# A fused block on one core: the first chunk normalised, turned and projected before the other loads are worked on

## The chip, the cores and the metric

The kernel runs on one core of a Trainium2 chip. The metric is the device time of one execution in microseconds (us); less is better. A core has five engines that run their own instruction queues side by side and meet at semaphores: TensorE (PE, with its weight loads shown apart as PEld), VectorE (DVE), ScalarE (ACT), GpSimd (POOL) and SyncE (SP, which here only issues transfers). Each queue is worked off in order.

## The reference, cut to what matters

x has 2 x 1024 tokens of 128 channels. Four blocks follow, each on the layer norm of its input, with a residual: a gated convolution block, a feed-forward block, attention with 16 heads, and the feed-forward block again. The change lies in the opening of the first one:

```python
h = _rmsnorm(x, norm_w)               # x is here already layer-normed
h = _linear(h, in_w, in_b)
gate, val = (h[..., :DI], h[..., DI:])
gate = jax.nn.sigmoid(gate)
a = _dwconv(val, dwa_k, dwa_b, 1, 2)
...
b = _dwconv(val, sym_k, sym_b, K_SYM // 2, K_SYM // 2)
b = jax.nn.silu(b)
...
y = _linear(y, fuse_w, fuse_b)
y = gate * y
y = _linear(y, out_w, out_b)
```

## The kernel before

The 2048 tokens are 16 tiles of 128, and four chunks (0 to 3) of four tiles; chunks 0 and 1 are the first batch, 2 and 3 the second. Everything is in float32. There is no scheduler: the program text of each engine is the order, and every wait is written out.

The opening goes like this. SP loads x chunks 0 and 1, then the weights hb, ha and fuse, then x chunks 2 and 3. DVE takes statistics of a chunk (`x_stats`, L807), aggregates them for a batch (`x_vars`, L815 to L819), and ACT takes the square roots for a batch (`first_std`, L545). With these DVE forms the coefficients (`x_coefs`, L826 and L827) and normalises a chunk into `h` (`x_norm`, four instructions of L833; the last of a chunk counts up `xn_ready`). In the code before, the statistics of chunk 2 stand between the variances and the coefficients of the first batch.

PE turns weights and tokens with an identity: `in_n` (L1101), `hb_n` and `ha_n` (L1107, together `hh`), `fu_n` (L1112), the tiles of `h` (helper `turn`, L1120; one chunk is four turns), and a table of bias vectors `vec_n` (L1203). ACT copies each result from PSUM to SBUF: `ev` (L535) makes `in_T`, `hh_T`, `fu_T` and `vcol`, `turn_copy` (L530) makes `hT`. The in projection is the helper `wide` (L1133): one product of 128 x 128 weights with the 512 tokens of a chunk, which the trace shows as two matmuls. A batch has eight of them in the order of `IN_ORDER`; the first four give `val` (L557 on ACT), the last four `gate` (L554, a sigmoid). Every eviction needs a bias out of `vcol`. Between the fourth `val` and the first `gate` ACT takes the square roots of the second batch, and then loads the sigmoid's table.

PSUM has eight banks. `wide` goes around banks 2 to 5; turned tokens use banks 0 and 1; before the change `hh` and `fu` are turned into banks 2 and 3, so the first `wide` waits until `fu_T` is copied (`setup_ev` at 3).

After the second batch's projections come the convolutions on DVE and PE, the folded weights, the first feed-forward block, attention (16 half quads of 8 steps; scores at L1338 and L1356, exponentials on ACT at L739, values at L1389, row maxima on DVE at L995), and the second feed-forward block.

Of the kernel before, what the change touches and what calls it, by code (L numbers as in the profile page):

```python
# [21 lines left out]
P = 128  # L22
B, L, D = 2, 1024, 128
NT = B * L // P
BT = L // P
CH = 512
NCH = B * L // CH
TC = CH // P
DI = 2 * D
KC = DI // P  # L30
# [90 lines left out]
NVEC = SYM_X + 4  # L121
ROW_B = 2 * P + KC * DS

TURN_MIX, TURN_F1, TURN_QKV, TURN_F2 = (NCH * i for i in range(4))
TOK_MIX, TOK_F1, TOK_V, TOK_AO, TOK_F2 = [0, 1, 2, 3], [4, 5, 6, 7], [8, 9, 10, 11], [12, 13, 14, 15], [16, 17, 18, 19]
VAR0 = (0, 2, 2 + NCH, 2 + 2 * NCH)
WIDE_IN = 0
IN_ORDER = [(0, 2), (0, 3), (1, 2), (1, 3), (0, 0), (0, 1), (1, 0), (1, 1)]
# [20 lines left out]
def build(nc, ins, out):  # L149
# [3 lines left out]
    with ctx:  # L153
        def sb(name, shape, dt=F32):
            return ctx.enter_context(nc.sbuf_tensor(name, shape, dt))

        def sem(name):
            return ctx.enter_context(nc.semaphore(name))
# [5 lines left out]
        fu_n = sb("fu_n", [P, KC, DI])  # L164
# [14 lines left out]
        vec_n = sb("vec_n", [NVEC, P])  # L179
# [4 lines left out]
        ident = sb("ident", [P, P])  # L184
        vcol = sb("vcol", [P, NVEC])
        in_T = sb("in_T", [P, 4, D])
        hh_T = sb("hh_T", [P, 4, P])
        fu_T = sb("fu_T", [P, 2, DI])
# [28 lines left out]
        hT = sb("hT", [P, B * L])  # L217
# [33 lines left out]
        at = 4 * DI + 4 * P  # L251
# [9 lines left out]
        def bank(i):  # L261
            return ps[i // 2][:, i % 2 * CH:(i % 2 + 1) * CH]
# [10 lines left out]
        s_w_in, s_w_taps, s_w_mix, s_vec = sem("s_w_in"), sem("s_w_taps"), sem("s_w_mix"), sem("s_vec")  # L273
# [7 lines left out]
        setup_mm, setup_ev, tern_ready, ua_ready = sem("setup_mm"), sem("setup_ev"), sem("tern_ready"), sem("ua_ready")  # L281
# [5 lines left out]
        turn_mm, turned = sem("turn_mm"), sem("turned")  # L287
# [226 lines left out]
        def _(act):  # L514
# [12 lines left out]
            def turn_copy(i):  # L527
                c = i % NCH
                act.wait_ge(turn_mm, i + 1)
                act.activation(hT[:, c * CH:(c + 1) * CH], bank(i % 2), ACT.Copy).then_inc(turned, 1)  # L530

            def ev(k, dst, src, func=ACT.Copy, **kw):

                act.wait_ge(setup_mm, k)
                act.activation(dst, src, func, **kw).then_inc(setup_ev, 1)  # L535

            def flat(w):
                return w[:, :, :].rearrange("p m o -> p (m o)")
# [21 lines left out]
            first_std(0)  # L560
            act.wait_ge(s_norm, 16)
            ev(1, flat(in_T), bank(1), ACT.Identity, scale=norm_col[:, 0:1])
            ev(2, flat(hh_T), bank(2))
            ev(3, flat(fu_T), bank(3))
            turn_copy(TURN_MIX)
            turn_copy(TURN_MIX + 1)
            ev(4, vcol[:, :], bank(7)[:, 0:NVEC])
            act.wait_ge(setup_ev, 4)
# [189 lines left out]
        def _(dve):  # L758
# [44 lines left out]
            def x_stats(c):  # L803

                dve.wait_ge(s_x[c], 16)
                for i in range(TC * c, TC * (c + 1)):
                    dve.bn_stats(st[:, 0, i, :], x[:, i, :]).then_inc(dve_step, 1)  # L807
                steps[0] += TC

            def x_vars(b):  # L810

                lo, hi = BT * b, BT * (b + 1)
                dve.wait_ge(dve_step, steps[0])
                for i in range(lo, hi):
                    dve.bn_aggr(mv[:, 0, i, :], st[:, 0, i, :]).then_inc(dve_step, 1)  # L815
                steps[0] += BT
                dve.wait_ge(dve_step, steps[0])
                settled(dve.tensor_scalar(small[:, 0, 0, lo:hi], mv[:, 0, lo:hi, 1], EPS_LN, None, ALU.add))
                dve.scalar_tensor_tensor(out=small[:, 0, 1, lo:hi], in0=small[:, 0, 0, lo:hi], scalar=EPS_RMS,  # L819
                                         in1=mv[:, 0, lo:hi, 1], op0=ALU.mult, op1=ALU.add).then_inc(var_ready, 1)  # L820
# [9 lines left out]
            def x_norm(c):  # L830

                for i in range(TC * c, TC * (c + 1)):
                    ins = dve.tensor_scalar(h[:, i, :], x[:, i, :], small[:, 0, 5, i:i + 1],  # L833
                                            small[:, 0, 7, i:i + 1], ALU.mult, ALU.add)
                ins.then_inc(xn_ready, 1)
# [1 line left out]
            x_stats(0)  # L837
            x_stats(1)
            x_vars(0)
            x_stats(2)  # L840
            x_coefs(0)
            x_norm(0)
            x_norm(1)
            x_stats(3)
            x_vars(1)
            dve.wait_ge(ident_ready, 1)
# [218 lines left out]
            for u in range(AMONG, NU):  # L1065
                n, at = divmod(u, 2 * HT)
# [29 lines left out]
        def _(pe):  # L1096
# [3 lines left out]
            for m in range(4):  # L1100
                mm = pe.transpose(bank(1)[:, m * P:(m + 1) * P], in_n[:, m, :], ident[:, :])  # L1101
            mm.then_inc(setup_mm, 1)
            pe.wait_ge(s_w_fold, 16 * 3)
            for i, src in enumerate((hb_n, ha_n)):
                for k in range(KC):
                    at = (2 * i + k) * P
                    mm = pe.transpose(bank(2)[:, at:at + P], src[:, k * P:(k + 1) * P], ident[:, :])  # L1107
            mm.then_inc(setup_mm, 1)
            for a in range(2):
                for o in range(KC):  # L1110
                    at = a * DI + o * P
                    mm = pe.transpose(bank(3)[:, at:at + P], fu_n[:, o, a * P:(a + 1) * P], ident[:, :])  # L1112
            mm.then_inc(setup_mm, 1)

            def turn(i, src):

                if i >= 2:
                    pe.wait_ge(turned, i - 1)
                for t in range(TC):
                    mm = pe.transpose(bank(i % 2)[:, t * P:(t + 1) * P], src(t), ident[:, :])  # L1120
                mm.then_inc(turn_mm, 1)

            def turn_h(f, i):
                c = i % NCH
                pe.wait_ge(xn_ready, f * NCH + c + 1)
                turn(i, lambda t: h[:, TC * c + t, :])

            def wide(i, pairs):

                if i >= 4:  # L1130
                    pe.wait_ge(wide_read, i - 3)
                for k, (w, a) in enumerate(pairs):
                    mm = pe.matmul(bank(2 + i % 4), w, a, start=(k == 0), stop=(k == len(pairs) - 1))  # L1133
                mm.then_inc(wide_mm, 1)
# [58 lines left out]
                            mm.then_inc(wide_mm, 1)  # L1193


            for b in range(B):
                for q in range(2):
                    if (b, q) == (0, 1):
                        pe.wait_ge(setup_ev, 1)
                    turn_h(0, TURN_MIX + 2 * b + q)  # L1200
                if b == 0:
                    pe.wait_ge(s_vec, 16 * 11)
                    pe.transpose(bank(7)[:, 0:NVEC], vec_n[:, :], ident[0:NVEC, 0:NVEC]).then_inc(setup_mm, 1)  # L1203
                    pe.wait_ge(setup_ev, 3)
                for at, (q, m) in enumerate(IN_ORDER):
                    c = 2 * b + q
                    pe.wait_ge(turned, TURN_MIX + c + 1)
                    wide(WIDE_IN + b * len(IN_ORDER) + at, [(in_T[:, m, :], hT[:, c * CH:(c + 1) * CH])])
            pe.wait_ge(turned, TURN_MIX + NCH)
            pe.wait_ge(wide_read, WIDE_IN + 8 + 4)  # L1210
            pe.wait_ge(diag_ready, 1)
# [6 lines left out]
            for k in range(KC):  # L1218
                pe.transpose(bank(4)[:, k * P:(k + 1) * P], ow_n[:, k * P:(k + 1) * P], ident[:, :])
                at = 2 * P + k * DS  # L1220
# [12 lines left out]
            for k in range(KC):  # L1233
                mm = pe.matmul(bank(3)[:, DI:DI + DS], hh_T[:, KC + k, :], ob_T[:, DI + k * DS:DI + (k + 1) * DS],
                               start=(k == 0), stop=(k == KC - 1))
            mm.then_inc(setup_mm, 1)
            for k in range(KC):
                mm = pe.matmul(bank(4)[0:DS, 0:1], a_n[:, k, :], vcol[:, DWA_B + k:DWA_B + k + 1],
                               start=(k == 0), stop=(k == KC - 1))
            mm.then_inc(setup_mm, 1)  # L1240
            for k in range(KC):
                mm = pe.matmul(bank(4)[:, 1:2], hh_T[:, k, :], vcol[:, PW_B + k:PW_B + k + 1],
                               start=(k == 0), stop=(k == KC - 1))
# [3 lines left out]
            for m in range(KH):  # L1247
                mm = pe.transpose(bank(5)[0:RANK, m * P:(m + 1) * P], u_n[:, m, :], ident[:, :])
# [4 lines left out]
            for k in range(KC):  # L1253
                mm = pe.matmul(bank(5)[:, k:k + 1], bm_n[:, k * P:(k + 1) * P], v1[:, :], start=True, stop=True)
# [4 lines left out]
            for r in range(4):  # L1259
                mm = pe.matmul(bank(r // 2)[:, r % 2 * DI:(r % 2 + 1) * DI], xy_x[:, r, :, :].rearrange("p c i -> p (c i)"),  # L1260
                               fu_T[:, 1, :], start=True, stop=True)
            mm.then_inc(setup_mm, 1)
            pe.wait_ge(setup_ev, 13)
            for k in range(KC):
                mm = pe.matmul(bank(7)[:, 0:1], hh_T[:, KC + k, :], v2[:, k:k + 1],
                               start=(k == 0), stop=(k == KC - 1))
# [4 lines left out]
            for o in range(KC):  # L1271
                pe.matmul(bank(7)[:, 4 + o:5 + o], fu_T[:, 0, o * P:(o + 1) * P], v3[:, :], start=True, stop=False)
                mm = pe.matmul(bank(7)[:, 4 + o:5 + o], fu_T[:, 1, o * P:(o + 1) * P], w1[:, :], start=False, stop=True)
# [6 lines left out]
            for m in range(KH):  # L1280
                mm = pe.transpose(bank(2)[:, m * P:(m + 1) * P], tern_pr[:, m * P:(m + 1) * P], ident[:, :])
# [3 lines left out]
            for m in range(KH):  # L1285
                mm = pe.matmul(bank(3)[:, m * P:(m + 1) * P], tern_fc[:, m, :], ident[:, :], start=False,
                               stop=(m == KH - 1))
            mm.then_inc(setup_mm, 1)
            for c in range(NCH):
                b, q = divmod(c, 2)  # L1290
# [235 lines left out]
```

## Time and profile before

| | us |
|---|---|
| median of 3 runs | 531.9 (531.49 to 533.49) |
| the profiled execution's own time | 531.72 |
| its span, first to last instruction | 529.9 |

| engine | busy us | share |
|---|---|---|
| PE | 496.9 | 94% |
| DVE | 438.9 | 83% |
| ACT | 358.1 | 68% |
| POOL | 70.2 | 13% |

The page gives each engine's busy time, and the chain that ended last, followed back from the last instruction: that chain is PE for 82%, DVE for 8% and ACT for 5% of the span. A timeline row gives start, duration and work; in brackets stands how long the engine was idle before it, and what ended that. The mean granted clock of TensorE is 0.977 of full speed in the records; the records of the clock begin only at its first change, so the opening is read from the spacing of the rows.

### The profile page before, as it was taken

How to read it: one execution, taken by the hardware profiler on the slowest of the kernel's cores; microseconds unless marked ns; L12 is line 12 of the kernel's file. 1: busy time of each engine (PE TensorE's matmuls, PEld its weight loads, DVE VectorE, ACT ScalarE, POOL GpSimd, SP SyncE). 2: the span in 40 equal slices, each digit the busy share in tenths (PEclk: the TensorE clock that was granted, in tenths of full speed). 3: DMA queues.
4: the chain of work that ended last, by engine and by line, in shares of the span. 5: the costliest groups of instructions: out<-in, count | busy, mean ns of one | idle time of the engine just before them, and what ended most of it. 6: DMA issues, size and time to landing. Idle time of an engine off the chain costs nothing.

```text
span 529.9 us, 10281 instructions
## 1 busy us (share of the span) xinstructions
PE 496.9 (94%) x4118; PEld 226.8 (43%) x4118; DVE 438.9 (83%) x654; ACT 358.1 (68%) x691; POOL 70.2 (13%) x89
## 2 busy tenths in 40 slices
PE   3999999999799999999999999999999999998797
PEld 2454556756333333333333333333333333332476
DVE  4599349948898999999999999999999999921953
ACT  2645314364107888888888888888888888888431
POOL 4199940000010001001001000000000000000000
PEclk9999999999857999999999999999999999999999
DMA  8100000053410202002002001001100000000001
GB/s 212 39 2 2 1 9 1 1 183 109 156 30 1 63 22 80 2 2 77 7 1 68 17 1 54 31 1 38 46 2 2 2 2 3 1 1 2 0 21 60
DMA packets 14109, 17.96 MB, mean 34 GB/s; under 512 B 3599, under 2 KB 10174, under 8 KB 13550
## 3 DMA queue, kind: packets, MB, share of 16 engines
q1 hardware_dynamic: 13036, 16.58, 10.5%
q0 software_dynamic: 240, 0.46, 0.4%
q8 instruction: 32, 0.52, 0.4%
q10 hardware_dynamic: 786, 0.27, 0.2%
q14 instruction: 15, 0.12, 0.1%
HBM read 11.70 MB, written 5.24 MB: 32 GB/s over the span
## 4 chain that ended last, share of the span: by engine, by line
PE 82%; DVE 8%; ACT 5%; DMA 2%; SPq 1%; issue 1%; ACTq 0%; DVEq 0%
PE ps L1338 31%; PE ps L1389 26%; PE ps L1133 6%; PE ps L1143 6%; DVE mx L995 4%; PE ps L1154 2%; ACT gate L739 2%; PE ps L1356 2%; PE ps L1179 1%; PE ps L1165 1%; PE ps L1190 1%; PE ps L1120 1%; DMA x<-in_L_attn_a_x 1%; PE ps L1314 1%; ACT acc L739 1%
## 5 line engine op out<-in xcount | busy, mean ns | idle before, releaser
L995 DVE TENSOR_REDUCE mx<-ps 128x1 f32<-128x1024 f32 x256 | 312.7, 1224 | 15.0 <-PE ps L1338 12.7
L1338 PE MATMUL ps<-kt,qt 62*128 62x512 f32 x512 | 194.2, 462 | 7.3 <-DVE mx L995 4.4
L1356 PE MATMUL ps<-qt,kt 64*128 64x512 f32 x512 | 183.9, 451 | 0.8 <-ACT gate L739 0.7
L739 ACT ACTIVATE acc<-ps 128x512 f32<-128x512 f32 x256 | 138.4, 602 | 26.0 <-PE ps L1356 20.9
L739 ACT ACTIVATE gate<-ps 128x512 f32<-128x512 f32 x256 | 138.2, 602 | 15.8 <-PE ps L1356 12.8
L1338 PEld LDWEIGHTS ps<-kt,qt 62*128 62x128 f32 x512 | 79.6, 192 | 109.6 <-DVE mx L995 79.8
L1389 PE MATMUL ps<-gate,val 128*32 128x256 f32 (+1 forms) x976 | 81.0, 404 | 3.8 <-ACT gate L739 3.8
L1389 PE MATMUL ps<-acc,val 128*32 128x256 f32 (+1 forms) x976 | 80.5, 402 | 0.9 <-ACT acc L739 0.9
L1356 PEld LDWEIGHTS ps<-qt,kt 64*128 64x128 f32 x512 | 75.6, 186 | 12.4 <-ACT gate L739 6.4
L498 POOL TENSOR_TENSOR nm_s<-nm,nm_s 16x128 f32<-16x128 f32 x16 | 7.6, 476 | 265.4 <-ACT nm L717 265.4
L1389 PEld LDWEIGHTS ps<-gate,val 128*32 128x32 f32 x976 | 19.3, 108 | 47.1 <-ACT gate L739 23.5
L1389 PEld LDWEIGHTS ps<-acc,val 128*32 128x32 f32 x976 | 19.2, 108 | 45.5 <-ACT acc L739 24.1
L1143 PEld LDWEIGHTS ps<-wp_T,acc 128*128 128x128 f32 x256 | 29.5, 192 | 2.4 <-issue 2.2
L1133 PE MATMUL ps<-hT,fc_T 128*128 128x512 f32 x64 | 29.5, 595 | 0.7 <-issue 0.7
L1143 PE MATMUL ps<-wp_T,acc 128*128 128x128 f32 x256 | 29.6, 275 | 0.0
L904 DVE TENSOR_TENSOR x<-ps,x 128x512 f32<-128x512 f32 x12 | 8.3, 690 | 25.3 <-PE ps L1143 25.1
L457 POOL TENSOR_SCALAR xr<-x,xr_c,small 128x128 f32<-128x128 f32 x16 | 26.7, 1680 | 11.8 <-DVE small L856 11.8
L651 ACT ACTIVATE gate<-ps 128x512 f32<-128x512 f32 x28 | 16.5, 597 | 10.9 <-PE ps L1133 9.8
L880 DVE SCALAR_TENSOR_TENSOR acc<-val,ksym,acc 128x512 f32<-128x512 f32 x32 | 21.6, 748 | 0.0
L951 DVE TENSOR_TENSOR acc<-gate 128x512 f32<-128x512 f32 x28 | 18.2, 685 | 3.1 <-ACT gate L651 3.0
L530 ACT ACTIVATE hT<-ps 128x512 f32<-128x512 f32 x16 | 9.4, 597 | 13.8 <-PE ps L1120 13.8
L492 POOL COPY val<-us 128x256 f32<-128x256 f32 x8 | 3.1, 400 | 112.6 <-DVE us L969 66.3
(182 smaller groups left out, 370.5 us busy)
## 6 DMA issues: line engine op xcount, KB each, us to landing
qt<-q_scr SPq DMA_DIRECT2D x64, 64.0 KB
kt<-k_scr SPq DMA_DIRECT2D x32, 128.0 KB
x<-in_L_attn_a_x SPq DMA_DIRECT2D x4, 256.0 KB, 5.4
q_scr<-attn SPq DMA_DIRECT2D x4, 256.0 KB, 2.2
k_scr<-attn SPq DMA_DIRECT2D x4, 256.0 KB, 2.4
q_scr<-gate SPq DMA_DIRECT2D x4, 256.0 KB, 2.1
k_scr<-gate SPq DMA_DIRECT2D x4, 256.0 KB, 2.3
qt<-nm_s SPq DMA_DIRECT2D x64, 4.0 KB
```

The lines of the kernel that those rows point to most:

```text
L457: pool.tensor_scalar(xr[:, i, :], x[:, i, :], xr_c[:, i:i + 1], small[:, 0, 6, i:i + 1], ALU.mult, ALU.add).then_inc(xr_step, 1)
L651: act.activation(relu[:, n % NR, :], bank(2 + i % 4), ACT.Relu).then_inc(wide_read, 1)
L739: act.activation(pexp[step % NPB][:, j, :], bank(e_bank(slot)), ACT.Exp, scale=SCALE).then_inc(e_read, 1)
L880: ins = dve.scalar_tensor_tensor(out=dst, in0=src, scalar=ksym[:, k, j:j + 1], in1=dst, op0=ALU.mult, op1=ALU.add)
L951: dve.tensor_tensor(r2_buf[:, c % 2, m, :], r, r, ALU.mult).then_inc(sq_ready, 1)
L995: dve.tensor_reduce(mx[:, item % 2, at:at + 1], pair(lo), AX.X, ALU.max).then_inc(m_read, 1)
L1133: mm = pe.matmul(bank(2 + i % 4), w, a, start=(k == 0), stop=(k == len(pairs) - 1))
L1143: mm = pe.matmul(bank(6 + i % 2)[:, t * P:(t + 1) * P], a, w, start=(k == 0), stop=(k == len(group) - 1))
L1154: mm = pe.matmul(bank(CONV_BANKS[r])[QD * c:QD * (c + 1), :], diag[rows, j, :], val[rows, b, KC - 1, q * CH + j:q * CH + j + CH], start=(j ...
L1338: mm = pe.matmul(bank(m_banks(M_UNIT[u])[keys]), qt[r][rows, half, jj, c * P:(c + 1) * P], kt[r][rows, jj, keys, :], start=True, stop=True)
L1356: pe.matmul(bank(e_bank(slot)), kt[r][rows, jj, s // TC, s % TC * P:(s % TC + 1) * P], qt[r][rows, half, jj, :], start=True, stop=True).th ...
L1389: mm = pe.matmul(bank(O_BANK)[VW * j:VW * (j + 1), cols], v4[n % NV][:, s, j, lo:lo + VW], pexp[step % NPB][:, j, cols], start=first and l ...
```

## The change

Three engines get another order in the opening; no arithmetic is added or left out. On DVE the statistics of chunk 2 go behind the normalisation of chunks 0 and 1. On PE the turns of the fuse weights go behind those of chunk 0; the first projection follows, then chunk 1's turns, the second projection, the bias table and the other six. On ACT the copy of chunk 0 goes ahead of that of the fuse weights. `hh` is turned into bank 6 and `fu` into bank 7, and the first projection waits for `in_T` alone (`setup_ev` at 1). The wait for `fu_T` now stands at the bias table, which uses bank 7 too.

```diff
@@ ACT
             ev(1, flat(in_T), bank(1), ACT.Identity, scale=norm_col[:, 0:1])
-            ev(2, flat(hh_T), bank(2))
-            ev(3, flat(fu_T), bank(3))
+            ev(2, flat(hh_T), bank(6))
             turn_copy(TURN_MIX)
+            ev(3, flat(fu_T), bank(7))
             turn_copy(TURN_MIX + 1)
@@ DVE
             x_vars(0)
-            x_stats(2)
             x_coefs(0)
             x_norm(0)
             x_norm(1)
+            x_stats(2)
             x_stats(3)
@@ PE, the turns of fu_n taken out behind those of hb_n and ha_n (now bank 6)
-            for b in range(B):
-                for q in range(2):
-                    if (b, q) == (0, 1):
-                        pe.wait_ge(setup_ev, 1)
-                    turn_h(0, TURN_MIX + 2 * b + q)
-                if b == 0:
-                    pe.wait_ge(s_vec, 16 * 11)
-                    pe.transpose(bank(7)[:, 0:NVEC], vec_n[:, :], ident[0:NVEC, 0:NVEC]).then_inc(setup_mm, 1)
-                    pe.wait_ge(setup_ev, 3)
-                for at, (q, m) in enumerate(IN_ORDER):
-                    c = 2 * b + q
-                    pe.wait_ge(turned, TURN_MIX + c + 1)
-                    wide(WIDE_IN + b * len(IN_ORDER) + at, [(in_T[:, m, :], hT[:, c * CH:(c + 1) * CH])])
+            def in_wide(b, at):
+                q, m = IN_ORDER[at]
+                c = 2 * b + q
+                pe.wait_ge(turned, TURN_MIX + c + 1)
+                wide(WIDE_IN + b * len(IN_ORDER) + at, [(in_T[:, m, :], hT[:, c * CH:(c + 1) * CH])])
+
+            turn_h(0, TURN_MIX)
+            for a in range(2):
+                for o in range(KC):
+                    at = a * DI + o * P
+                    mm = pe.transpose(bank(7)[:, at:at + P], fu_n[:, o, a * P:(a + 1) * P], ident[:, :])
+            mm.then_inc(setup_mm, 1)
+            pe.wait_ge(setup_ev, 1)
+            in_wide(0, 0)
+            turn_h(0, TURN_MIX + 1)
+            in_wide(0, 1)
+            pe.wait_ge(s_vec, 16 * 11)
+            pe.wait_ge(setup_ev, 3)
+            pe.transpose(bank(7)[:, 0:NVEC], vec_n[:, :], ident[0:NVEC, 0:NVEC]).then_inc(setup_mm, 1)
+            for at in range(2, len(IN_ORDER)):
+                in_wide(0, at)
+            turn_h(0, TURN_MIX + 2)
+            turn_h(0, TURN_MIX + 3)
+            for at in range(len(IN_ORDER)):
+                in_wide(1, at)
```

PE's row from the turned input weights to the second batch's projections, in the kernel before (`ps` is PSUM; L1120 turns tokens, L1133 is the in projection, an x counts instructions in a row):

```order
L1101 MATMUL ps<-ident,in_n 128x128 x4
L1107 MATMUL ps<-ident,hb_n 128x128 x2
L1107 MATMUL ps<-ident,ha_n 128x128 x2
L1112 MATMUL ps<-ident,fu_n 128x128 x4
L1120 MATMUL ps<-ident,h 128x128 x8
L1203 MATMUL ps<-ident,vec_n 128x21
L1133 MATMUL ps<-hT,in_T 128x512 x8
L1120 MATMUL ps<-ident,h 128x128 x8
L1133 MATMUL ps<-hT,in_T 128x512 x8
```

The same stretch of PE after the change (other line numbers: L1114 is the turn of tokens, L1200 that of the fuse weights, L1127 the projection, L1208 the bias table):

```order
L1101 MATMUL ps<-ident,in_n 128x128 x4
L1107 MATMUL ps<-ident,hb_n 128x128 x2
L1107 MATMUL ps<-ident,ha_n 128x128 x2
L1114 MATMUL ps<-ident,h 128x128 x4
L1200 MATMUL ps<-ident,fu_n 128x128 x4
L1127 MATMUL ps<-hT,in_T 128x512
L1114 MATMUL ps<-ident,h 128x128 x4
L1127 MATMUL ps<-hT,in_T 128x512
L1208 MATMUL ps<-ident,vec_n 128x21
L1127 MATMUL ps<-hT,in_T 128x512 x6
L1114 MATMUL ps<-ident,h 128x128 x8
L1127 MATMUL ps<-hT,in_T 128x512 x8
```

Chunk 0's turns moved ahead of the fuse weights' turns, and the first two projections moved ahead of the bias table; chunk 1's turns stand between those two.

On DVE the difference lies around the first batch's coefficients (`st` statistics, `mv` their aggregate, `small` the roots and coefficients):

```order
 L819 SCALAR_TENSOR_TENSOR small<-small,mv 128x8 [waits dve_step]
-L807 BN_STATS st<-x 128x6 [waits s_x2]
-L807 BN_STATS st<-x 128x6 x3
 L826 RECIPROCAL small<-small 128x2x8 [waits std_ready]
 L827 SCALAR_TENSOR_TENSOR small<-mv,small 128x8 [waits dve_step]
 L833 TENSOR_SCALAR h<-x,small 128x128 [waits dve_step]
 L833 TENSOR_SCALAR h<-x,small 128x128 x7
+L807 BN_STATS st<-x 128x6 [waits s_x2]
+L807 BN_STATS st<-x 128x6 x3
```

The four instructions that wait for the load of chunk 2 moved behind the eight that write `h`.

## Rows read from the trace of the kernel before

**Rows 1.** Chain of work that ended last, opening: start us, us, what.

```profile
3.31 6.45 DMA x<-in_L_attn_a_x
...
11.04 1.12 DVE h L833 x4
...
25.50 7.13 PE ps L1133 x16
```

**Rows 2.** Timeline of DVE: start us, us, work [idle before <-what ended it].

```profile
7.50 0.17 DVE L819 SCALAR_TENSOR_TENSOR small<-small,mv 128x8 f32<-128x8 f32 x1
9.78 0.87 DVE L807 BATCH_NORM_STATS2 st<-x 128x6 f32<-128x128 f32 x4 [2.12 <-DMA x<-in_L_attn_a_x]
10.57 0.23 DVE L826 RECIPROCAL small<-small 128x16 f32<-128x16 f32 x1
...
11.04 2.14 DVE L833 TENSOR_SCALAR h<-x,small 128x128 f32<-128x128 f32 x8
...
14.88 0.17 DVE L819 SCALAR_TENSOR_TENSOR small<-small,mv 128x8 f32<-128x8 f32 x1
...
21.25 0.25 DVE L826 RECIPROCAL small<-small 128x16 f32<-128x16 f32 x1 [5.43 <-ACT small L545]
```

**Rows 3.** Timeline of PE, opening; durations run to the last result.

```profile
8.90 0.69 PE L1107 MATMUL ps<-ident,hb_n 128*128 128x128 f32 x2 [2.81 <-DMA fu_n<-in_L_attn_a_fuse_w]
9.39 0.63 PE L1107 MATMUL ps<-ident,ha_n 128*128 128x128 f32 x2
9.81 1.06 PE L1112 MATMUL ps<-ident,fu_n 128*128 128x128 f32 x4
12.21 2.20 PE L1120 MATMUL ps<-ident,h 128*128 128x128 f32 x8 [1.34 <-DVE h L833]
...
14.57 9.26 PE L1133 MATMUL ps<-hT,in_T 128*128 128x512 f32 x16
```

**Rows 4.** Timeline of ACT, opening.

```profile
7.93 0.22 ACT L545 ACTIVATE small<-small 128x16 f32<-128x16 f32 x1
8.05 0.67 ACT L535 ACTIVATE in_T<-ps,norm_col 128x512 f32<-128x512 f32 x1
...
13.37 0.60 ACT L530 ACTIVATE hT<-ps 128x512 f32<-128x512 f32 x1 [1.86 <-PE ps L1120]
...
20.43 0.69 ACT L557 ACTIVATE val<-ps,vcol 128x512 f32<-128x512 f32 x1 [0.17 <-PE ps L1133]
21.02 0.21 ACT L545 ACTIVATE small<-small 128x16 f32<-128x16 f32 x1
```

**Rows 5.** Timeline of PE's weight loads; each wide is two.

```profile
15.58 0.34 PEld L1133 LDWEIGHTS ps<-hT,in_T 128*128 128x128 f32 x1 [0.52 <-ACT hT L530]
...
17.29 0.34 PEld L1133 LDWEIGHTS ps<-hT,in_T 128*128 128x128 f32 x1 [0.52 <-issue]
...
18.94 0.19 PEld L1133 LDWEIGHTS ps<-hT,in_T 128*128 128x128 f32 x1 [0.46 <-issue]
19.37 0.19 PEld L1133 LDWEIGHTS ps<-hT,in_T 128*128 128x128 f32 x1 [0.24 <-issue]
```

**Rows 6.** Stretches by engine: busy us (x instructions), PEclk is the granted clock.

```profile
core 0: us, PE busy (x) PEld busy (x) DVE busy (x) ACT busy (x) POOL busy (x), PEclk, DMA share, GB/s
...
17.00:30.00 13.00, 12.20 (x33) 5.62 (x32) 8.67 (x28) 10.03 (x16) 5.84 (x4) 1.00 0.00 0
...
142.00:158.00 16.00, 14.58 (x26) 6.41 (x27) 14.70 (x14) 0.42 (x2) 1.67 (x2) 0.50 0.21 54
158.00:166.00 8.00, 7.17 (x34) 2.89 (x33) 5.81 (x6) 5.08 (x9) 0.00 (x0) 0.52 0.01 2
```

**Rows 7.** Chain of work that ended last, attention's first steps.

```profile
161.71 0.79 PE ps L1356
...
163.47 1.01 PE ps L1389 x8
...
165.64 0.58 PE ps L1389 x8
```

More of the change, by code:

```diff
@@ L1106, in _ @@
                     at = (2 * i + k) * P
[L1107 to L1112, printed above, removed]
+                    mm = pe.transpose(bank(6)[:, at:at + P], src[:, k * P:(k + 1) * P], ident[:, :])
             mm.then_inc(setup_mm, 1)
```

## The prediction

> **What bounds the kernel now.** I read the page first: PE is busy 94% of the span and the chain that ended last is PE for 82% of it, so a change in the first 25 us counts only as far as it starts PE's long unbroken work earlier. Then the chain of the opening stretch: it comes out of the load of x chunk 2, goes through DVE's statistics of that chunk (9.78) although nothing that PE needs next depends on them, through the reciprocal, four tiles of h, PE's turns at 12.21 and the in projections from 14.57, then over ACT (fourth val, square root, table load, four gates, hT) to the second batch's projections at 25.50 [rows 1 to 4]. From there PE runs without a long break. So the time of interest is the start of that second block, 25.50, and every link up to it.
>
> The engines' timelines show the slack. DVE is done with the variances of chunks 0 and 1 at 7.67 and idles 2.12 us for the load of chunk 2, while the roots that it wants are there at 8.15 (ACT 7.93 + 0.22) [rows 2, 4]. PE idles 2.81 us for the fuse weights' load until 8.90, works until 10.87 and idles 1.34 us for h at 12.21 [rows 3]. PE's weight loads tell the clock [rows 5]: two halves of a wide take 1.71 us between 15.58 and 17.29 (0.85 each, 1.2 GHz), and one half 0.43 from 18.94 on (2.4 GHz); the two halves before 18.94 take 1.65, so the rise lies just ahead, at about 18.9. Later the granted clock is 0.50 from 142 to 158 and 0.52 from 158 to 166 [rows 6]: at full clock for the last 0.3 us, it rose near 165.6.
>
> **Roots before chunk 2.** Statistics of chunk 2 go behind `x_norm(1)`. The reciprocal then starts at 8.18 instead of 10.57 (before the second batch it started 0.02 after its root [rows 2, 4]). From its start to h's is 0.47, four tiles take 1.12 [rows 1], eight 2.14 [rows 2]: chunk 0 is normalised at 9.77 (12.16 before), chunk 1 at 10.79. The moved statistics follow at 10.79, their load having landed by 9.76 [rows 1]; the variances of chunks 2 and 3 end at 10.79 + 0.87 + (15.05 - 13.18) = 13.5 instead of 15.05 (13.18 is the end of the eight tiles [rows 2]). Their reader, the second square root, starts only behind the fourth val (21.02) [rows 4]; so moving them costs nothing, and would cost only if the fourth val came before 13.5.
>
> **PE's new sequence.** Turned hb and ha are set by the load: 8.90 to 9.81 [rows 3]. Chunk 0's turns can now start at 9.86, hardly waiting. Four turns take 0.85 at the low clock (two take 0.42, 9.39 to 9.81) and are complete 1.06 after the start [rows 3]: PE is free at 10.71, the result stands at 10.92, ACT's copy of 0.60 [rows 4] ends at 11.56. Turned fuse weights fill just that gap: 10.71 to 11.56, the same four turns as before, only later; their copy to fu_T (11.8 to 12.4) no longer stands ahead of hT, and its first reader on PE is the vec turn. In the order there are no more instructions than before. The other PSUM banks cost nothing by themselves: hb/ha/fuse no longer sit in the banks that the first projections write, which is what lets `wide` start without waiting for fu_T. The added wait for in_T is met at 8.72 [rows 4].
>
> First wide: starts 11.61, needs 1.87 at the low clock (1.01 for the first half, 14.57 to 15.58, and 0.85 [rows 5]) to 13.5; turns of chunk 1, 0.85, to 14.3; second wide, 1.71, to 16.0; the vec turn with its waits breaks PE for about 0.4 (before, the eight turns were complete at 14.41, so issued by about 14.2, and the wide starts at 14.57 [rows 3]), to 16.4; third wide to 18.1, the fourth behind it. vcol is then ready at about 16.8, so ACT takes the first val near 16.8 and the second 0.6 to 0.7 behind; the vals wait for PE as before [rows 4].
>
> **The clock decides the size.** Without a rise before 20.1, the fourth wide would be issued at 19.8 and the fourth val start at 20.09, against 20.43. With the rise at 18.88 the fourth wide has 0.96 of slow work left, which becomes 0.48; it is complete at 19.53 and the fourth val starts at 19.57: gain 0.86. From the fourth val, 20.43, to the second block, 25.50, is a chain of ACT's work (val, root, table load, four gates, hT) that stays 5.07 long [rows 1, 4]: PE's turns for it would be complete near 23.4, ACT is free near 24.0. So 25.50 becomes 24.64, DVE's coefficients and convolution hang on the same square root, and POOL's residuals on DVE; all move together.
>
> Where is the rise? The trace has two. Before 18.9 PE had turned from 12.21 on, and run wides from 14.57: 6.7 or 4.3 us. Before 165.6 the attention matmuls ran from 161.71, behind a wait for ACT [rows 7]: 3.9 us. The nearest pair is 4.3 and 3.9, counted from the matmuls, not from the turns. In the new order the wides run from 11.6 with turns of 0.85 in between, and from 14.3 with only the vec break: 15.9 to 18.6 by 4.3, and 20.7 if counted from behind the vec break. I take the middle count, 18.6 to 18.9, because the break of 0.4 is no longer than what preceded the wides at 14.57. Bounds: at 15.9 the gain is 2.1 (second wide done at 15.9, first val 16.6, then three of ACT's steps of 0.59, 20.43 to 21.02 [rows 4]: 18.37); at 20.7 it is 0.34.
>
> I read the Trainium skill on this: "TensorE: Matmul & The Clock Gate", section "Part 4: PE-mode transpose", says that the full clock does not engage for transposes. By it the rise stays near 18.9 and the sum is a gain of 0.9; without it, by the earlier rises worked out as rival (a), it would be about 2.8. The stretch from 12.21 to 18.9 alone contradicts neither. The same page's section "Part 1: The HAM clock gate (the "warmup" mystery)" says that the number of slow matmuls differs from run to run; the four times shown (531.49 to 533.49, and 531.72) do scatter, but no row here says by what.
>
> **Sum.** The profiled execution took 531.72, with a span of 529.9 and 1.8 around it; the median of the runs is 531.9. 531.72 - 0.86 = 530.9, and taken from the median 531.0. I forecast 530.9.
>
> **Does anything give it back?** Loads: DMA is idle from 17 to 30, with a share of 0.00 [rows 6], so no later stage waits for a fixed arrival. The rise near 165.6 need not move with the work. A half step of attention takes 2.17 at the low clock (163.47 to 165.64), and the eight matmuls that begin it 1.01 there and 0.58 at the high one [rows 7], so one slow half step more or less is up to 0.9 either way (2.17 x 0.43 / 1.01). This belongs to the range.
>
> **Rivals.** (a) Turns count as work for the clock. Then PE's unbroken row begins at 8.90, and the rise lies between 8.90 + 4.3 = 13.2 and 8.90 + 6.7 = 15.6. At 13.2: first wide to 13.35, turns to 13.8, second wide to 14.65, vcol near 15.2, and from there ACT is the bound, first val 15.24, fourth 17.01, gain 3.4. At 15.6 the second wide ends at 15.8, first val 16.5, fourth 18.3, gain 2.1. So 528.3 to 529.6, middle 528.9. For it: PE no longer idles from 10.87 to 12.21, and turns and wides follow each other without a gap until 16.0. Against it: the comparison of the two rises above. (b) The broken-up row delays the rise. Wide, turns, wide, vec, where before eight wides stood in one piece: if the clock rises only behind all of it, wides five to eight also run slowly. They start at 19.84 and cost 0.85 more each. From a rise at about 21.7 on, PE's turns for the second batch come after ACT is free and the gain is gone; with no rise at all until they are through, they end at 26.7, the turned chunk is copied at 28.4 and the second block starts about 2.9 late: 534.6. Against it: from 16.4 on PE has nothing to wait for, and 4.3 behind that is 20.7. (c) The change does nothing, since hb/ha/fuse land later than h is ready: the load sets PE's start at 8.90, chunk 0 is ready at 9.77; only a load 2.4 us later would make the old order just as good: 531.7. The row shows the load as just in balance.
>
> **Chances.** Forecast 0.58 (529.6 to 531.5 by its bounds of 2.1 and 0.34, with a half step about it), (a) 0.33, (b) 0.05, (c) 0.04. 0.5% is 2.66 us, about what a measurement of this kernel can tell from no change. Faster than that: most of (a), and a little of the forecast where the half step adds: 0.30. Slower: (b) at its end: 0.05. Within: 0.65. The range, 528.2 to 532.0, leaves out the far end of (a), and (b).
>
> **What would show it.** Reciprocal at about 8.2, chunk 0's turns at 9.9 behind ha without a wait, the first wide at 11.6: these show the moved work right. The spacing of the wides' weight loads, 0.85 or 0.43, gives the rise: near 18.9 for the forecast, at 13 to 16 for (a), past 21 for (b). The second block's start against 25.50 is the gain; if the total moves by something else, the stretch at the low clock around 142 to 166 is where to look. A wait of PE for xn_ready at 9.8, or of the vec turn for fu_T, would prove the new sequence wrong.

## The result and the profile after

The changed kernel takes 530.41 us in the median of its runs, the kernel before 531.92 in the runs beside them (531.9 at first). The ratio is 0.9966 with a 95% interval of 0.9949 to 0.9982: 1.0 to 2.7 us faster, 1.8 in the middle (the medians differ by 1.5). That is less than 0.5%. One of the nine runs of the changed kernel took 1453.83 and, as a slow one, stands outside the ratio. The forecast was 530.9, a gain of 0.9. The time came out near it; the way there did not.

The profiled execution took 530.41 with a span of 528.6; before it was 531.72 and 529.9, so this pair differs by 1.3. Its chain of work in the opening (start us, us, what) answers to [rows 1]:

```profile
1.24 4.92 DMA x<-in_L_attn_a_x
...
8.18 0.23 ACT small L545
...
8.43 0.27 DVE small L826
...
8.92 1.13 DVE h L833 x4
...
10.09 1.12 PE ps L1114 x4
11.21 0.85 PE ps L1200 x4
12.06 1.97 PE ps L1127 x2
14.04 0.85 PE ps L1114 x4
14.89 0.97 PE ps L1127 x2
15.86 0.18 PE ps L1208
...
16.06 0.20 ACT vcol L535
...
16.29 2.43 ACT val L557 x4
...
23.10 7.13 PE ps L1127 x16
```

The load of chunk 2 and its statistics are gone from the chain. It starts at chunk 1's load, which landed at 6.16, some 0.5 later than what let DVE go on at 5.7 before; so h is ready at 10.05 and not 9.77. PE waits 0.28 for it, by its timeline:

```profile
10.09 1.12 PE L1114 MATMUL ps<-ident,h 128*128 128x128 f32 x4 [0.28 <-DVE h L833]
```

From there PE works without a gap until the second batch's tokens are turned, at 22.25. The second block of projections starts at 23.10, against 25.50 [rows 1]: the opening is 2.40 shorter.

The clock can be read in the same rows: chunk 0's turns take 1.12 to their last result, the fuse weights' follow 0.85 later, the first wide (one product of the in projection) takes 1.97, chunk 1's turns 0.85, but the second wide takes only 0.97. It rose within that wide, near 15, where [rows 5] put it at 18.9. Ahead of it PE had run only turns and the first wide, which began 3 us earlier. And the four vals stand back to back for 2.43, behind vcol: there ACT is the bound, which it was not before [rows 4].

Then a part is lost again. The same instruction of ACT in the two traces is 2.39 us earlier after the change up to 123, 2.20 from 124 on (PE waits 1.22 instead of 1.03 for the first k), 2.11 at the start of attention, and 1.38 behind 167. The chain there answers to [rows 7]:

```profile
159.60 0.79 PE ps L1362
...
161.37 1.01 PE ps L1395 x8
...
163.53 1.01 PE ps L1395 x8
...
165.50 0.58 PE ps L1395 x8
...
166.74 0.57 PE ps L1395 x8
```

Two half steps start with 1.01 here, at 161.37 and 163.53, and one did before [rows 7]. The clock came back near 165.6 before the change and near 165.2 after it, while the work stood about three quarters of a slow half step further on. That costs 0.73 of the 2.40.

### The profile page after: what moved, and what is told of

The parts are those of the page before. It is cut to its first block, busy times and chain, and to the rows that moved or that the text cites. A ratio compares the mean times of both kernels' runs of the same rounds, so it can differ in the third digit from the quotient of the medians.

```text
span 528.6 us, 10281 instructions
## 1 busy us (share of the span) xinstructions
PE 498.6 (94%) x4118; PEld 228.3 (43%) x4118; DVE 438.3 (83%) x654; ACT 358.3 (68%) x691; POOL 70.2 (13%) x89
## 2 busy tenths in 40 slices
DMA packets 14110, 17.96 MB, mean 34 GB/s; under 512 B 3600, under 2 KB 10175, under 8 KB 13551
## 4 chain that ended last, share of the span: by engine, by line
PE 82%; DVE 8%; ACT 5%; DMA 2%; issue 1%; SPq 1%; ACTq 0%; DVEq 0%
PE ps L1344 31%; PE ps L1395 26%; PE ps L1137 6%; PE ps L1127 6%; DVE mx L995 4%; PE ps L1148 2%; ACT gate L739 2%; PE ps L1362 2%; PE ps L1173 1%; PE ps L1159 1%; PE ps L1184 1%; PE ps L1114 1%; PE ps L1320 1%; ACT acc L739 1%; DMA x<-in_L_attn_a_x 1%
## 5 line engine op out<-in xcount | busy, mean ns | idle before, releaser
L1127 PE MATMUL ps<-hT,fc_T 128*128 128x512 f32 x64 | 29.8, 600 | 0.7 <-issue 0.7
L893 DVE SCALAR_TENSOR_TENSOR gate<-ps,cb,gate 128x512 f32<-128x512 f32 x8 | 5.5, 744 | 16.0 <-ACT cb L626 11.2
```

## Experiments

Each time stands beside runs of the kernel before on the same chip (medians 531.6 to 531.7).

**Which half of the change.** e1 has DVE's lines only:

```diff
             x_vars(0)
-            x_stats(2)
             x_coefs(0)
             x_norm(0)
             x_norm(1)
+            x_stats(2)
             x_stats(3)
```

> Only DVE's half of the change: the statistics of chunk 2 behind the first normalisation; PE, ACT and the PSUM banks as in the kernel before. Theory: what the change gives comes from h being ready at 9.8 instead of 12.2, which closes PE's idle time, lets the clock rise at 12.5 to 16 instead of 18.9, and the new order on PE adds little. Then PE goes from the fuse weights' turns straight to both chunks' turns, the first projection starts near 12.8, the fourth val near 17.3 to 18.5, the second block of projections at 22.4 to 23.6 (25.50 before, 23.10 after the whole change), and the total is within 0.5 us of the changed kernel: 529.8 to 530.9. Rival: the order on PE and ACT is what does it (the copy of fu_T ahead of hT, eight turns in one piece and the wait for fu_T hold the first projection back): second block not before 24.5, total 531 to 532.

Measured: 529.51, ratio 0.9961 (0.9942 to 0.9981); the second block starts at 21.69. Its chain:

```profile
9.63 0.85 PE ps L1112 x4
10.48 1.71 PE ps L1120 x8
12.19 0.22 PE ps L1203
12.41 4.19 PE ps L1133 x8
...
16.62 0.69 ACT val L557
...
21.69 7.13 PE ps L1133 x16
```

Fuse turns, eight turns, bias table and wides stand in one piece, and four wides are through at 16.6. In the median DVE's half alone comes out no worse than the whole change. Its opening even beat the expected 22.4, and its total the expected 529.8.

e2 has the other half: the changed kernel with DVE's lines put back.

> Only PE's and ACT's half of the change with the other PSUM banks; DVE takes the statistics of chunk 2 first, as in the kernel before, so h of chunk 0 is ready at 12.2. Theory: PE then idles from 9.8 to 12.2, since the fuse weights' turns now stand behind chunk 0's; first projection near 14.0, clock rise not before 15.5, second block at 24.8 to 26.0, total 531.3 to 532.5, no gain. Rival (the order on PE is what counts): second block at 23.1 to 24.0, total 529.8 to 530.9.

Measured: 531.5, ratio 1.0000 (0.9986 to 1.0013), second block at 23.96 in its profile. The total is the theory's. The opening of this one profile lies in the rival's range: chunk 2 had landed at 8.86 there (9.76 in rows 1), and the clock rose at about 15.5; but the kernel before reaches 23.54 in one of its own profiles (the table below). Without DVE's half, the order on PE, the other banks and the lifted wait for fu_T are worth nothing that can be measured.

**Do turns count for the clock?** e5 changes no order at all. It adds six turns to the kernel before, in PE's idle time ahead of h:

```diff
             mm.then_inc(setup_mm, 1)
+            for i in range(6):
+                pe.transpose(bank(7)[:, 0:P], hb_n[:, 0:P], ident[:, :])
```

> The kernel before, with six more turns of 128 x 128 (of hb, into an unused bank, read by nobody) behind the fuse weights' turns, in the 1.34 us in which PE waits for h; everything else stays. Theory 1, turns count for the clock: PE then works without a gap from 8.9 on, the clock rises between 12.3 and 15.7 instead of 18.9, though no matmul starts earlier, and the second block of projections starts at 22.6 to 24.0 instead of 25.50; total 529.0 to 530.5. Theory 2 (the one behind the prediction: only matmuls count): rise between 17.5 and 21, second block at 25.0 to 25.7, total 531.2 to 532.5.

Measured: 530.09, ratio 0.9956 (0.9942 to 0.9970). PE's timeline:

```profile
8.85 0.69 PE L1107 MATMUL ps<-ident,hb_n 128*128 128x128 f32 x2 [2.81 <-DMA fu_n<-in_L_attn_a_fuse_w]
...
10.62 1.36 PE L1115 MATMUL ps<-ident,hb_n 128*128 128x128 f32 x6
12.21 0.66 PE L1122 MATMUL ps<-ident,h 128*128 128x128 f32 x4 [0.23 <-DVE h L833]
...
14.04 6.28 PE L1135 MATMUL ps<-hT,in_T 128*128 128x512 f32 x14
```

Four turns of h take 0.66 instead of 1.06 to 1.12: the clock was up by 12.21, though nothing but turns had run since 8.85 and the first matmul came at 14.04. Theory 1 holds, a little earlier even than its 12.3. The wides then run at the full clock from the start, and the second block begins at 22.85, though h is turned from 12.21 on as before:

```profile
22.85 4.56 PE ps L1135 x10
```

Here the Trainium skill and the measurement differ: "TensorE: Matmul & The Clock Gate", section "Part 4: PE-mode transpose", says that the full clock does not engage for transposes. In this kernel's float32 turns it does, and the measurement decides. Whether these turns run in the mode that the page means, no view here shows.

**Where the opening's gain goes.** e3 fills PE's gaps at the start of attention in the kernel before, e4 does the same in the changed one:

```diff
             v(3)
             pe.wait_ge(turned, TURN_QKV + NCH)
+            for i in range(2):
+                pe.matmul(bank(1), att_T[:, 0, :], hT[:, 0:CH], start=True, stop=True)
...
                 unit(u)
+                pe.matmul(bank(1)[:, 0:2 * P], att_T[:, 0, :], hT[:, 0:2 * P], start=True, stop=True)
```

> The kernel before, with idle PE time in the start of attention filled: two products of 512 columns into a free PSUM bank at 137, while PE waits for the last q, k and v, and one of 256 columns behind each of the sixteen score units that follow; nobody reads them. Theory: the fall of the clock near 142 comes from the gaps of PE there and goes away; the scores keep DVE's pace (1.22 us each), and the first attention steps at 161.7 to 166 run at the full clock: 2 to 3 us less, 529 to 530. Rival (the slow stretch is hidden behind DVE and ACT, or the fall has another cause): same time, 531.5 to 532.5, or the granted clock still 0.50 there.

> The changed kernel with the same filling of PE at the start of attention. Theory: the change gains 2.4 us in the opening and gives back 1.0 us in the first attention steps, because the clock rises at about 165 in both kernels while the work is ahead by 2.3 us in the changed one. Without the low clock there, nothing is given back: 2.2 to 2.5 us faster than the kernel before with the same filling, at 526.5 to 527.7. Rival (the loss near 165 has another cause, a transfer or an engine that does not move with the opening): only 1.0 to 1.6 us faster than the kernel before with the filling.

Measured: e3 531.71, ratio 1.0001 (0.9983 to 1.0018); e4 530.2, ratio 0.9974 (0.9951 to 0.9997). Neither theory was met; the times are those of the two rivals (531.5 to 532.5; 1.0 to 1.6 faster than e3, measured 1.5). e3 shows what happened. Two stretches of it, then its chain:

```profile
core 0: us, PE busy (x) PEld busy (x) DVE busy (x) ACT busy (x) POOL busy (x), PEclk, DMA share, GB/s
138.00:160.00 22.00, 22.00 (x70) 10.03 (x70) 19.93 (x18) 0.42 (x2) 2.41 (x4) 1.00 0.25 80
162.00:168.00 6.00, 5.72 (x30) 2.46 (x30) 3.58 (x3) 3.78 (x9) 0.00 (x0) 0.50 0.01 3
```

```profile
157.22 0.66 PE ps L1338 x2
157.88 0.63 PE ps L1456 x2
158.51 0.66 PE ps L1338 x2
...
160.33 1.28 ACT L739
...
162.28 0.79 PE ps L1356
...
164.05 1.02 PE ps L1389 x8
...
166.21 1.01 PE ps L1389 x8
```

The filling kept the clock up from 138 to 160, and that saved nothing there: a score unit (two matmuls of L1338, then a row maximum on DVE) with its filling (L1456) takes 0.66 + 0.63 = 1.29, and PE is busy all 22.00 us. In the kernel before two units take 2.53 at the low clock (DVE is busy with their two maxima for 2.36 of it), 1.27 each:

```profile
142.13 1.23 PE ps L1338 x2
143.38 1.24 DVE mx L995
144.66 1.23 PE ps L1338 x2
```

So the filling took what the full clock gave, and e3 does not show what the low clock alone costs in the units. DVE idles 0.17 of each 2.53 there; an estimate from that is a cost of at most 1.4 us in the sixteen units. Then PE waits 1.29 while ACT loads the exponential's table, the clock falls at about 161.8, and now it is low in the very steps that PE bounds: the last gap ahead of these steps decides. The two kernels could not be told apart by this pair; and e4's profile (534.74) has a further low stretch, from 122.9 to 129.7, behind a wait of PE for the first k.

e6 and e7 close that gap too, with one exponential of 128 values while ACT is idle:

```diff
+            act.activation(w1[:, :], norm_col[:, :], ACT.Exp)
             negate(0)
```

> The kernel before with the filling of e3, and one exponential of 128 values on ACT behind the last q and k, so that the table of the exponential is loaded while ACT is idle near 140 and not between the first scores and the first weights of attention (1.28 us at 159.8, when PE waits). Theory: in e3 the clock fell at 161.8 because of this one gap of PE, and the low clock costs time in the attention steps alone; with the gap closed the clock stays up from 19 to the end of attention, and the first steps at 161 to 166 run at the full clock: 528.0 to 529.7. Rival: the table load was hidden, or the clock falls all the same: 531 to 532.

> The changed kernel with the same filling and the same early table load as e6. Theory: the part of the opening's gain that the change gives back (2.4 us at 104, 1.4 us behind 167 in the two profiles) goes to the clock's rise near 165, which stays where it is; with no low clock there the gain of the opening is kept: 2.0 to 2.6 us faster than e6. Rival (something else that does not move with the opening, as the landing of q and k at 124): 1.0 to 1.7 us faster than e6.

> The kernel before, with the early load of the exponential's table alone (as in e6), without any filling of PE. Theory: 1.28 us of table load leave the path at 160, and PE's gap there closes; the low clock from 142 on stays, since PE's gaps at 137 to 142 are untouched, and the first steps still run at the low clock until the rise near 163 to 165. So about half of e6's gain: 529.8 to 530.8. Rival 1: the load is all of e6's gain, 528.3 to 529.3. Rival 2: the load was hidden behind the shift's transfer, 531.3 to 532.

Measured: e6 528.7, ratio 0.9950 (0.9935 to 0.9965). The half steps of e6 run at 1.23 from the first on:

```profile
160.81 0.57 PE ps L1390 x8
...
162.04 0.57 PE ps L1390 x8
...
163.27 0.57 PE ps L1390 x8
```

e10, the early table load alone: 531.27, ratio 0.9990 (0.9979 to 1.0001), under the expected half and next to its second rival. Its steps begin earlier than before (163.47 in rows 7) but three of the half steps are slow instead of one:

```profile
161.76 1.01 PE ps L1390 x8
...
163.92 1.01 PE ps L1390 x8
...
166.08 1.01 PE ps L1390 x8
...
167.76 0.57 PE ps L1390 x8
```

Neither the filling (e3, nothing) nor the load (e10, 0.4 us) is worth much alone; together they give 2.9 (1.9 to 3.5). Each removes one cause of the same slow steps and leaves the other.

e7: 527.99, ratio 0.9945 (0.9926 to 0.9965), only 0.7 faster than e6 in the medians and so short of both expectations. Its eight runs fall in two groups: five from 527.1 to 528.4, and three from 530.3 to 530.4 with a mean granted clock of 0.990 to 0.993, which is a further stretch at the low clock. e6 had two late ones as well, at 530.1 and 530.8, but with a granted clock of 0.999, so without such a stretch; the scatter of the opening (next table) would be enough for them. In the two profiles, 528.49 and 527.10, neither has a low stretch between the opening and the end of attention. There the second blocks start at 23.54 and 22.25, 1.29 apart, and the totals are 1.39 apart: without slow steps nothing is given back in this pair. That much bears the theory out. Its size was wrong, because the opening's gain is not always 2.4, as the next table shows.

**The opening differs from execution to execution.** e3, e6 and e10 have the opening of the kernel before, e4 and e7 that of the changed one; so there are four and three profiles of the same code (the rise is read, as in [rows 5], from where the spacing of PE's rows halves):

| opening as | profile of | chunk 2 landed | clock rose at about | second block starts |
|---|---|---|---|---|
| before | kernel before | 9.76 | 18.9 | 25.50 |
| before | e3 | 9.40 | 18.5 | 25.11 |
| before | e10 | 9.27 | 16.8 | 24.23 |
| before | e6 | 9.09 | 15.6 | 23.54 |
| changed | changed kernel | (not on the chain) | 15.0 | 23.10 |
| changed | e4 | (not on the chain) | 13.6 | 22.64 |
| changed | e7 | (not on the chain) | 13.4 | 22.25 |

The means are 24.6 and 22.7: the change is worth about 1.9 in the opening, and the pair of profiles compared above is the one with the latest of the old openings. That agrees with the 1.8 of the timed runs, which are known only to lie between 1.0 and 2.7.

The loss of 1.1 in that pair belongs to the profile of the kernel before at least as much as to the change. Against it e1's lead falls from 3.81 to 2.88 in the same way, e2's from 1.54 to 0.48, e5's from 2.65 to 1.54 and e9's from 2.48 to 1.4 (the same instructions of ACT, behind the opening and near the end). From 136 to 167 the granted clock is 0.61 in that profile and 0.56 in the changed kernel's, e1's, e2's, e5's and e9's; its mean of 0.977 came in 5 of the 65 runs of the kernel before beside the experiments. So it had the latest rise in the opening and an unusually short low stretch in attention, and its total is an ordinary one. Whether anything is given back over many executions, the runs do not tell.

**Does the bias table hold the changed kernel back?** e9 turns it behind the first projection instead of the second:

```diff
             in_wide(0, 0)
-            turn_h(0, TURN_MIX + 1)
-            in_wide(0, 1)
             pe.wait_ge(s_vec, 16 * 11)
             pe.wait_ge(setup_ev, 3)
             pe.transpose(bank(7)[:, 0:NVEC], vec_n[:, :], ident[0:NVEC, 0:NVEC]).then_inc(setup_mm, 1)
+            turn_h(0, TURN_MIX + 1)
+            in_wide(0, 1)
```

(with the copy to vcol ahead of chunk 1's hT on ACT)

> The changed kernel with the bias table turned right behind the first projection (and copied to vcol ahead of chunk 1's hT), instead of behind the second one. In the profile of the changed kernel vcol came at 16.06, the first val at 16.29, and then the four vals stood back to back for 2.43 us: ACT was the bound there, while in e1 vcol was ready at about 12.6 and the vals waited for PE. Theory: the place of the bias table is why the whole change is no faster than DVE's half alone; with the table early, vcol is ready near 14.3, the vals wait for PE again (no four in one piece), the fourth val starts 0.3 to 0.8 us earlier for the same rise of the clock, the total is 529.4 to 530.2. Rival: the vals are late because PE is, and nothing changes: four vals back to back, the fourth at 17.5 to 18.0, 530.4.

Measured: 530.07, ratio 0.9966 (0.9954 to 0.9978). ACT's timeline:

```profile
14.24 0.19 ACT L535 ACTIVATE vcol<-ps 128x21 f32<-128x21 f32 x1 [1.59 <-PE ps L1206]
...
15.78 2.01 ACT L557 ACTIVATE val<-ps,vcol 128x512 f32<-128x512 f32 x3
17.96 0.69 ACT L557 ACTIVATE val<-ps,vcol 128x512 f32<-128x512 f32 x1 [0.17 <-PE ps L1127]
```

vcol is 1.8 earlier and the last val waits for PE again, but the fourth val starts at 17.96, against about 18.0 in the changed kernel, with the rise of the clock within 0.2 of it. The total lies in the theory's range, but the fourth val is no earlier: PE's pieces behind each other set its time, and not the place of the table, so the reason that the theory gave falls. Why DVE's half alone came out as well as the whole change is thus not settled beyond this: in e1's profile the clock rose at about 13.5, 1.5 earlier than in the changed kernel's, and PE had no break. With medians 0.9 apart and overlapping intervals the two are not told apart.

**A faster version.** e8 takes DVE's half, the fillings and the table load of e6, and turns the identity 24 times while PE waits for the first loads:

```diff
             pe.wait_ge(ident_ready, 1)
+            for i in range(14):
+                pe.transpose(bank(0)[:, 0:P], ident[:, :], ident[:, :])
             pe.wait_ge(s_w_in, 16)
...
+            for i in range(10):
+                pe.transpose(bank(0)[:, 0:P], ident[:, :], ident[:, :])
```

> DVE's half of the change alone (e1), the filling and the early table load of e6, and PE's idle time in the opening filled with 24 turns of the identity (14 ahead of the in weights' turns, 10 behind them, into bank 0). Theory: turns count for the clock, so it has risen by 8.7, turns and projections from there on run at the full clock, the second block of projections starts at 20.3 to 21.6, and with e6's part the total is 524 to 526.5. Rival (turns do not count): rise as in e1 or later, second block at 21.7 to 23, total no better than e1 with e6's part, 526.5 to 528.

Measured: 525.5, ratio 0.9891 (0.9872 to 0.9910); PE's timeline in the profile (the one late run of six, 528.68):

```profile
1.54 3.08 PE L1101 MATMUL ps<-ident 128*128 128x128 f32 x14 [1.54 <-POOL ident L435]
4.71 0.66 PE L1104 MATMUL ps<-ident,in_n 128*128 128x128 f32 x4
...
9.73 0.66 PE L1125 MATMUL ps<-ident,h 128*128 128x128 f32 x4 [0.29 <-DVE h L834]
...
11.56 7.13 PE L1138 MATMUL ps<-hT,in_T 128*128 128x512 f32 x16
...
20.37 1.98 PE L1138 MATMUL ps<-hT,in_T 128*128 128x512 f32 x4 [0.80 <-ACT hT L530]
```

The turns of the in weights at 4.71 already take 0.66 for four, and eight wides run at the full clock from 11.56; now PE waits for h and for ACT, not for its own clock. The second block starts at 20.37.

e11 adds one product ahead of the first score unit, where PE waits for k.

> e8 with one more product of 512 columns (0.86 us, into a free bank) ahead of the first score unit, where PE waits 1.0 to 1.6 us for the first k to come back from memory. In the profile of e8, a run of 528.68 against 525.4 to 525.7 of the other five, the clock fell at 120.4 behind this wait, and stayed low for 6.8 us. Theory: the wait of PE is what lets the clock fall there; with it filled no run shows the fall, and all runs lie at 525.2 to 526. Rival: the fall has another cause (the stretch of units and projections behind it), and one run in four to six is still near 528.

Measured: 525.47, ratio 0.9890 (0.9870 to 0.9911). Five runs lie at 525.0 to 526.1, one at 528.51 with a granted clock of 0.994. So the filling did not remove the late run, as the rival had it; its cause stays open. The clock fell behind this wait in the profiles of e4 (1.47 us) and e8 (1.59), and not behind waits of 0.87 to 1.46 in the other ten that have it, so its length alone does not tell them apart. e8 and e11 are the fastest kernels here, 6.1 and 6.2 us below the kernel before in the medians.

## Why the prediction was right, and where not

- **Roots before chunk 2: right.** The reciprocal started 0.02 behind its root, h of chunk 0 took 0.49 and 1.13 from there as worked out. It was all 0.25 later, for chunk 1's load.
- **PE's new sequence: right in its order.** First wide at 12.0 (forecast 11.6, 0.3 of it from the later h), no wait for fu_T, the vec turn at 15.8 between the second wide and the third. But PE did wait 0.28 for h, which the text had named as a sign against the sequence: it took chunk 0 as ready at 9.77, and with chunk 1's load 0.5 later the balance of load and h tipped.
- **"The nearest pair is 4.3 and 3.9, counted from the matmuls, not from the turns": wrong.** This is the step that failed. Two rises were too few to tell the cases apart, and e5 decides it: turns alone lifted the clock. The rise at 18.9 that the sum starts from was also the latest of four in the same opening. So rival (a) held in the opening: rise near 15.0, between its 13.2 and 15.6; ACT the bound behind vcol, as (a) had it; gain 2.40 of its 2.1 to 3.4, against the 0.86 of the sum. Its total, 528.3 to 529.6, did not come, since it too set the terms behind the opening at zero.
- **From the fourth val to the second block 5.07: right**, 5.1 (18.0 to 23.10).
- **"One slow half step more or less is up to 0.9": right in kind.** It was 0.73, in just the place named, but put in the range as a spread; in the pair of profiles it took a third of the gain. The wait for k, which the text did not name, took 0.2.
- **Sum.** For the pair: 2.40 - 0.73 - 0.28 in the waits for k and in the score units - 0.08 in the rest = 1.31, and 531.72 - 1.31 = 530.41. The forecast of 530.9 was close because the term of the opening was too small by 1.5 and the terms behind it, 1.1 of loss, were set at zero. That the two errors nearly cancelled is luck. Against the mean openings of the table the term is too small by 1.0.
- Rival (b), a later rise, did not come: in none of the three profiles of the changed opening did the clock rise later than 15.0. Rival (c) stood on the balance of load and h; the load landed at 8.70 and h at 10.05, so it did not decide.

## What to carry to other kernels

Here, idle time of PE in an opening at the low clock cost time even where nothing waited for its work, since it put off the rise of the clock (e5). Look first for such idle time ahead of the first long row of matmuls, and fill it with turns. In e5 that gave as much as the reordering did. One profile is one draw of where the clock rises and falls; the same opening started its second block anywhere within 2 us, so a gain of 1 us is read from many runs, and a place in the trace from several profiles.

## What the runs showed of the hardware

- Float32 turns alone brought the full clock: until 14.04 PE ran nothing else in e5, and by 12.21 four turns took 0.66 instead of 1.06.
- What the low clock costs depends on the work. It cost 0.7 to 0.9 for each half step of attention that it reached (2.16 against 1.23). The score units took 1.27 at the low clock and 1.29 at the full one with the filling in it (e3, ratio 1.0001), so filling is not free where PE has little idle time.
- A wait of PE of about 1.3 us for the exponential's table was followed by the fall of the clock in e3. Filling or early load alone gave 0 and 0.4 us, both together 2.9.
